# Down weights by quarters of the outputs, later turnings in the first unit, and more buffers for the last sums

## The diff under test

The down weights are laid out on the host by quarters of the 2048 outputs: a quarter's 11 chunks fill three strips (4, 4 and 3 chunks of 512 outputs), so a unit has 12 down strips, of which every third is loaded to 1536 columns when it is read directly. A routed tile does all its token blocks for one quarter, then for the next, and a strip's slot comes free as soon as its quarter is done. Its results go out as blocks of 128 x 512 through eight small buffers. Shared units keep their order of blocks. In the first unit the turnings of the next tile's tokens stand beside its last six pieces and no longer beside chunks 5 to 10. In the last unit the reloaded sums get buffers of their own: two in the old places, five in free slots of the ring, and the eighth block reuses one; two are loaded at chunk 4, five after the last up product, and VectorE adds the routed results two blocks ahead of the down products rather than one.

```diff
+NDN = 12
+NST = 2 * NCH + NDN
...
+    yq = [M.view(178432 + 2048 * r, 0, 128, 512, F32) for r in range(8)]
+    FREE = (NST * (NU - 1) + 2 * NCH + NDN) % RING
+    fin = [yst[0], yst[1]] + [M.view(R_W + 4096 * ((FREE + 2 * r) % RING), 0, 128, E, F32) for r in range(5)] + [yst[1]]
...
-    def halves_beside(u, c):
-        if u + 1 < NU and 5 <= c < 5 + HALF[u + 2] - HALF[u + 1]:
-            return [c - 5]
-        return []
+    def halves_beside(u, c, i):
+        nx = HALF[u + 2] - HALF[u + 1] if u + 1 < NU else 0
+        if is_shared(u):
+            k = 2 * c + i - (2 * NCH - nx)
+        else:
+            k = c - 5
+        return [k] if 0 <= k < nx else []
...
     def strip_freed(i):
-        u, k = i // 33, i % 33
+        u, k = i // NST, i % NST
         if k < 22:
             return (s_u if k % 2 else s_g), ITEM[u] + (k // 2 + 1) * len(pieces(u))
-        return s_dn, 4 * BLK[u + 1]
+        if is_shared(u):
+            return s_dn, 4 * BLK[u + 1]
+        return s_dn, 4 * BLK[u] + ((k - 22) // 3 + 1) * (places(u) // 128)
...
+    def filled(k):
+        return 1536 if k >= 22 and k % 3 == 0 else E
...
     def three_act():
+                if u == NU - 1 and c == 4:
+                    quarters_stored(act)
+                    for b in range(2):
+                        load_sums(b)
...
+            if u == NU - 1:
+                act.wait_ge(s_u, ITEM[NU])
+                for b in range(2, 7):
+                    load_sums(b)
+                for b in range(nb):
+                    act.wait_ge(s_ev, 4 * (BLK[u] + b + 1))
+                    act.dma_start(out=dout[b * 128:(b + 1) * 128, :], in_=fin[b]).then_inc(s_fs[b], 16)
+                    if b == 2:
+                        act.wait_ge(s_fs[1], 16)
+                        load_sums(7)
...
+            else:
+                for q in range(4):
+                    for b in range(nb):
+                        n, row = 4 * BLK[u] + q * nb + b, first_place(u) + b * 128
+                        act.wait_ge(s_ev, n + 1)
+                        act.dma_start(out=dys[row:row + 128, q * 512:(q + 1) * 512],
+                                      in_=yq[(n - Q0) % 8]).then_inc(s_sq[(n - Q0) % 8], 16)
...
     def three_pe():
-            for b in range(places(u) // 128):
-                for q in range(4):
-                    n = 4 * (BLK[u] + b) + q
-                    if n >= 3:
-                        pe.wait_ge(s_ev, n - 2)
-                    for c in range(NCH):
-                        j = 33 * u + 22 + c
-                        if b == 0 and q == 0:
-                            pe.wait_ge(*strip_here(j))
-                            pe.wait_ge(s_h, ITEM[u] + (c + 1) * len(pieces(u)))
-                        m = pe.matmul(PS(4 + n % 3), hid[:, c, b * 128:(b + 1) * 128],
-                                      ring[j % RING][:, q * 512:(q + 1) * 512], start=(c == 0), stop=(c == NCH - 1))
+            nb = places(u) // 128
+            order = [(b, q) for b in range(nb) for q in range(4)] if is_shared(u) else [
+                (b, q) for q in range(4) for b in range(nb)]
+            for m, (b, q) in enumerate(order):
+                n = 4 * BLK[u] + m
+                if n >= 3:
+                    pe.wait_ge(s_ev, n - 2)
+                for c in range(NCH):
+                    j = NST * u + 22 + 3 * q + c // 4
+                    if b == 0 and c % 4 == 0:
+                        pe.wait_ge(*strip_here(j))
+                    if m == 0:
+                        pe.wait_ge(s_h, ITEM[u] + (c + 1) * len(pieces(u)))
+                    mm = pe.matmul(PS(4 + n % 3), hid[:, c, b * 128:(b + 1) * 128],
+                                   ring[j % RING][:, (c % 4) * 512:(c % 4 + 1) * 512],
+                                   start=(c == 0), stop=(c == NCH - 1))
...
     def three_dve():
             if u == NU - 1:
                 combine(0)
+                combine(1)
...
-                if u == NU - 1 and b < 7:
-                    combine(b + 1)
+                    if u == NU - 1 and b < 6:
+                        combine(b + 2)
...
+def _host_dn(w):
+    a = np.zeros((4, 12, 128, 512), np.float32)
+    a[:, :NCH] = w.reshape(NCH, 128, 4, 512).transpose(2, 0, 1, 3)
+    return a.reshape(4, 3, 4, 128, 512).transpose(0, 1, 3, 2, 4).reshape(NDN, 128, E)
```

More of the change, by code:

```diff
@@ L68, in build_program @@
     dSGU = inp("shared_gu", [2, NCH, 2, 128, E]).ap()
-    dSDN = inp("shared_dn", [2, NCH, 128, E]).ap()
+    dSDN = inp("shared_dn", [2, NDN, 128, E]).ap()
     dRGU = inp("routed_gu", [NEXP * NCH * 2 * 128, E]).ap()
-    dRDN = inp("routed_dn", [NEXP * NCH * 128, E]).ap()
+    dRDN = inp("routed_dn", [NEXP * NDN * 128, E]).ap()
     dbias = inp("bias_kvqo", [1, 5120]).ap()
@@ L878, in build_program @@
     s_sto = [sem(f"rows_stored{r}") for r in range(2)]
+    s_sq = [sem(f"quarter_stored{r}") for r in range(8)]
     s_ga = [sem(f"places_loaded{r}") for r in range(S0 // 128)]
@@ L884, in build_program @@
     s_cb = sem("results_read")
+    s_fl = [sem(f"sums_reloaded{r}") for r in range(8)]
+    s_fs = [sem(f"output_stored{r}") for r in range(8)]
     s_rd = sem("logits_shifted")
@@ L892, in strip_freed, with quarters_stored @@
     def strip_freed(i):
-        u, k = i // 33, i % 33
+        u, k = i // NST, i % NST
         if k < 22:
             return (s_u if k % 2 else s_g), ITEM[u] + (k // 2 + 1) * len(pieces(u))
-        return s_dn, 4 * BLK[u + 1]
+        if is_shared(u):
+            return s_dn, 4 * BLK[u + 1]
+        return s_dn, 4 * BLK[u] + ((k - 22) // 3 + 1) * (places(u) // 128)
+    Q0, QN = 4 * BLK[1], 4 * BLK[NU - 1] - 4 * BLK[1]
+    def quarters_stored(engine):
+        for r in range(8):
+            engine.wait_ge(s_sq[r], 16 * ((QN + 7 - r) // 8))
     gu_bound = pool.to_reg(NEXP * 22 * 128 - 1)
-    dn_bound = pool.to_reg(NEXP * NCH * 128 - 1)
+    dn_bound = pool.to_reg(NEXP * NDN * 128 - 1)
+    def filled(k):
+        return 1536 if k >= 22 and k % 3 == 0 else E
     def strips_pool(lo, hi):
         for i in range(lo, hi):
-            u, k, r = i // 33, i % 33, i % RING
+            u, k, r = i // NST, i % NST, i % RING
             if i >= RING:
@@ L909, in strips_pool @@
                 rows = dSGU[v, k // 2, k % 2] if k < 22 else dSDN[v, k - 22]
-                pool.dma_start(out=ring[r], in_=rows).then_inc(s_f[r], 16)
+                w = filled(k)
+                pool.dma_start(out=ring[r][:, 0:w], in_=rows[:, 0:w]).then_inc(s_f[r], 16)
             elif TILE[u] < NEXP:
@@ L913, in strips_pool @@
                 rows = (dRGU[(e * 22 + k) * 128:(e * 22 + k + 1) * 128, :] if k < 22 else
-                        dRDN[(e * NCH + k - 22) * 128:(e * NCH + k - 21) * 128, :])
-                pool.dma_start(out=ring[r], in_=rows).then_inc(s_f[r], 16)
+                        dRDN[(e * NDN + k - 22) * 128:(e * NDN + k - 21) * 128, :])
+                w = filled(k)
+                pool.dma_start(out=ring[r][:, 0:w], in_=rows[:, 0:w]).then_inc(s_f[r], 16)
             else:
@@ L934, in three_pool @@
                     in_=xrow[p], in_offset=None).then_inc(s_sc, 16)
-        strips_pool(RING, 33 * NU)
-        last = BLK[NU - 1]
+        strips_pool(RING, NST * NU)
         pool.wait_ge(s_u, ITEM[NU - 1])
-        pool.wait_ge(s_sto[0], 16 * ((last + 1) // 2))
-        pool.wait_ge(s_sto[1], 16 * (last // 2))
+        quarters_stored(pool)
         for n in range(16):
@@ L970, in load, with load_sums @@
             act.dma_start(out=yst[n % 2], in_=src[b * 128:(b + 1) * 128, :]).then_inc(s_ld[n % 2], 16)
-        def store(dst, row, n):
-            act.wait_ge(s_ev, 4 * (n + 1))
-            act.dma_start(out=dst[row:row + 128, :], in_=yst[n % 2]).then_inc(s_sto[n % 2], 16)
+        def load_sums(b):
+            act.dma_start(out=fin[b], in_=dacc[b * 128:(b + 1) * 128, :]).then_inc(s_fl[b], 16)
         act.wait_ge(s_lg, 8)
@@ L992, in three_act @@
                     act.activation(out=sg[n % 2][:, 0:w], in_=PS(2 * (n % 2), 0, w), func=AF.Silu).then_inc(s_si, 1)
[L993 to L997, removed]
+                    for k in halves_beside(u, c, i):
+                        b, hf = k // 2, k % 2
+                        act.wait_ge(s_gt, HALF[u + 1] + k + 1)
+                        act.copy(out=xgT[(u + 1) % 2][:, 8 * hf:8 * hf + 8, b * 128:(b + 1) * 128],
+                                 in_=PB(7).rearrange("p (f t) -> p f t", t=128)).then_inc(s_gc, 1)
@@ L998, in three_act @@
             nb = places(u) // 128
             if u == NU - 1:
[L1000 to L1010, removed]
@@ L1011, in three_act @@
-        for r in range(2):
-            act.wait_ge(s_sto[r], 16 * ((BLK[NU] + 1 - r) // 2))
+                act.wait_ge(s_u, ITEM[NU])
[7 more added lines that the diff above has]
+                        load_sums(7)
+            elif u == 0:
+                for b in range(nb):
+                    act.wait_ge(s_ev, 4 * (b + 1))
```

(78 more changed lines are left out.)

## The program it belongs to

```python
x = x + attn(layernorm(x))       # 8 kv heads, 4 query heads each, d = 64, rope, causal
h = layernorm(x)
shared = silu(h @ Ws_gate) * (h @ Ws_up) @ Ws_down       # hidden 2 * 1408
scores = softmax(h @ W_g)                                # 8 experts
top_scores, top_idx = top_k(scores, 2)
out_e = (silu(h @ Wg[e]) * (h @ Wu[e])) @ Wd[e]          # hidden 1408, e = 0..7
x = x + sum of top_scores * out_(top_idx) + shared
```

## Where the time went without the edit

| of the slowest core | us or share |
|---|---|
| profiled execution's own time | 2904.59 us |
| its span | 2903.0 us |
| TensorE busy | 2487.8 us (86%) |
| matmuls of the gate and up products (L1041) | 1039.1 us busy, 57.7 us idle before |
| matmuls of the down products (L1068) | 540.0 us busy, 178.3 us idle before |
| VectorE, ScalarE, GpSimd busy | 971.2, 672.0, 449.1 us |
| granted TensorE clock, mean | 0.931 |
| strips of routed down weights, issue to landing | 52.3 us median, 88 of them |
| other cores' spans | 2833.4 to 2898.0 us |

### Its profile

How to read it: one execution, slowest core, us unless ns; L and a number is a source line. 1 busy time by engine, 2 the same in 40 slices (tenths; PEclk the granted TensorE clock), 3 DMA queues, 4 the chain that set the end, 5 groups by cost and what they waited for, 6 DMA issues and landing times.

```text
span 2903.0 us, 44222 instructions; the slowest of 8 cores (2833.4 to 2903.0 us)
## 1 busy us (share of the span) xinstructions
PE 2487.8 (86%) x16033; PEld 1350.0 (47%) x16033; DVE 971.2 (33%) x1792; ACT 672.0 (23%) x1105; POOL 449.1 (15%) x606
## 2 busy tenths in 40 slices
PE   3999889999988894997897887968969789779987
PEld 1444345555544442444563654636536465334433
DVE  3655688888766320120111101111111011101035
ACT  1330077777666210101010110101101111000000
POOL 3000100000000040002321332213223132111011
PEclk8999999999999897998898997989979899889998
DMA  9422391110011199759296592884948839999546
GB/s 200 131 67 40 81 268 46 38 38 16 23 38 70 41 216 236 128 204 181 58 186 135 109 187 68 164 156 81 195 102 152 153 82 192 192 170 189 134 155 250
DMA packets 118165, 375.29 MB, mean 129 GB/s; under 512 B 39876, under 2 KB 42180, under 8 KB 103108
## 3 DMA queue, kind: packets, MB, share of 16 engines
q0 software_dynamic: 88464, 219.32, 44.3%
q1 hardware_dynamic: 19704, 81.83, 8.2%
q10 hardware_dynamic: 9792, 71.31, 6.4%
HBM read 679.56 MB, written 94.37 MB: 267 GB/s over the span
## 4 chain that ended last, share of the span: by engine, by line
PE 65%; DMA 15%; another core or an unknown queue 7%; issue 5%; DVE 4%; ACT 2%; DVEq 1%; POOL 1%; SPq 0%; ACTq 0%; POOLq 0%
PE psum L1041 24%; PE psum L1068 16%; DMA arena<-routed_dn 10%; PE psum L389 4%; PE psum L598 4%; PE psum L553 3%; PE psum L533 3%; PE psum L568 2%; PE psum L358 2%; PE psum L370 2%; DVE arena L672 1%; DMA arena<-accs 1%; DMA arena<-x_tm 1%; DMA out_tm<-arena 1%
## 5 line engine op out<-in xcount | busy, mean ns | idle before, releaser
L1041 PE MATMUL psum<-arena 128*128 128x384 bf16 (+2 forms) x6336 | 1039.1, 325 | 57.7 <-issue 57.6
L1041 PEld LDWEIGHTS psum<-arena 128*128 128x128 bf16 x6336 | 625.3, 99 | 451.5 <-issue 78.4
L1068 PE MATMUL psum<-arena 128*128 128x512 bf16 x2288 | 540.0, 395 | 178.3 <-DMA arena<-routed_dn 152.6
L1068 PEld LDWEIGHTS psum<-arena 128*128 128x128 bf16 x2288 | 229.2, 100 | 483.5 <-issue 238.8
L1187 DVE TENSOR_TENSOR arena<-arena,psum 128x384 bf16<-128x384 bf16 (+2 forms) x198 | 106.8, 539 | 1029.9 <-PE psum L1041 919.5
L992 ACT ACTIVATE arena<-psum 128x384 bf16<-128x384 f32 (+2 forms) x198 | 94.9, 479 | 1384.3 <-PE psum L1041 1263.5
L672 DVE TENSOR_REDUCE arena<-psum 128x1 f32<-128x512 f32 (+1 forms) x608 | 371.0, 643 | 89.2 <-PE psum L536 45.9
L775 ACT ACTIVATE arena<-psum 128x512 bf16<-128x512 f32 x512 | 299.5, 597 | 118.9 <-PE psum L568 88.0
L1206 DVE COPY arena<-psum 128x512 f32<-128x512 f32 x144 | 99.6, 691 | 436.3 <-PE psum L1068 436.3
L533 PE MATMUL psum<-arena 128*128 128x512 bf16 (+1 forms) x608 | 220.1, 372 | 16.1 <-DVE arena L672 15.8
L553 PE MATMUL psum<-arena 128*128 128x512 bf16 x576 | 220.8, 383 | 8.1 <-ACT arena L775 7.3
(11 more groups left out here) (147 smaller groups left out, 1548.1 us busy)
## 6 DMA issues: line engine op xcount, KB each, us to landing
arena<-routed_gu POOLq DMA_DIRECT2D x176, 512.0 KB, 26.6
arena<-routed_dn POOLq DMA_DIRECT2D x88, 512.0 KB, 52.3
ys<-arena ACTq DMA_DIRECT2D x36, 1024.0 KB
arena<-x_tm SPq DMA_DIRECT2D x24, 1024.0 KB, 6.1
arena<-shared_gu POOLq DMA_DIRECT2D x44, 512.0 KB, 32.3
xs<-arena SPq DMA_DIRECT2D x1, 18432.0 KB, 106.6
arena<-xs SPq DMA_DIRECT2D x36, 512.0 KB, 15.5
arena<-shared_dn POOLq DMA_DIRECT2D x22, 512.0 KB, 75.3
```

The source lines that it names most:

```text
L1041: m = pe.matmul(PS(2 * (n % 2) + k, 0, w), ring[j % RING][:, f * 128:(f + 1) * 128], rhs, start=(f == 0), stop=(f == 15))
L1068: m = pe.matmul(PS(4 + n % 3), hid[:, c, b * 128:(b + 1) * 128], ring[j % RING][:, q * 512:(q + 1) * 512], start=(c == 0), stop=(c == NCH ...
```

## Timing with the edit

Change in run time: -5.7%.

The changed kernel takes 2749.37 us (median of 4 runs, 2740.27 to 2853.02); against the kernel before, the ratio is 0.943, 95% interval 0.934 to 0.952. The profiled execution took 2740.27 us, with a span of 2738.7 us on its slowest core, again core 7. Ratios leave out executions in which one die ran at a lower clock; medians do not.

A forecast was written before the change was run, and what follows sets the result against it. TensorE sets the expert part's pace but stops in three ways. Gains of 118 + 15 + 35 + 15 = 183 us take the profiled 2904.6 us to about 2722; 8 us added cost gives 2730 us, range 2675 to 2810.

The forecast's parts named there:

- down products that start with three strips: Routed tiles' down phase: by quarters, three strips are enough to start, and ring slots come free inside the phase.
- The waits for down strips: Routed tiles' first down group: TensorE's 152.6 us in 61 waits fall to 35 us, 118 us removed.
- needed a quarter of the tile later each: Routed tiles' down phase: strips after the first three are needed a quarter later each, with room for their loads.
- The clock: After the waits the granted clock is low, 0.86 against 0.91; fewer waits return perhaps 15 us.
- The first unit: The 40.1 us wait for scattered tokens, moved to the end of the first unit, should be covered: 35 us.
- The last unit: Two buffers force store, reload, add; removing this gives 24 us, counted as 15 because gathers, reloads and stores crowd together.
- Added cost: 108 more, smaller stores and one more, emptier strip per unit cost 8 us.
- the way in which the change could bring only some 40 us: If loads are bound by bytes everywhere, waits move to gate and up strips: about 2865 us; no separate chance given.

The follow-up runs named there:

- first four experiments: On one chip: changed kernel waiting for all 12 strips, 2863.07 us; with late freeing, 2819 to 2826; kernel before with the other two parts, 2869.69; changed kernel, early turnings, 2767.15.

## Afterwards

### Why the prediction was right, and where it was right by luck

The kernel was forecast at 2730 us (2675 to 2810) and took 2740 in the profiled execution (2749 median); the sum of gains was to be 175 us and was 164. That it came so close is in good part luck: the terms for the waits, the clock, the first unit and the added cost came out about 100 us worse together, and 88 us came from a place for which the forecast had no term. The mechanism that it named, down products that start with three strips, is right and is the largest part of the gain.

- **Main cause of the measured gain: the routed tiles by quarters, 120 to 130 of the 164 us.** With the other two parts alone the kernel took 2869.7 us, ratio 0.984 against 0.943 for the whole change. The quarters work in two ways, of which the prediction had one. A full tile's down products start when three strips are there: with a wait for all 12 put in, everything else kept, the kernel took 2863.1 us, and a down phase ran with a DMA share of 0.34 in place of 0.96. And the slots come free three at a time rather than all at the end: with late freeing put back, it took 2819 to 2826 us, through gaps in the overflow tiles on the cores of one die. The two costs, 120 and 80 us, do not add up to the gain. A wait for all 12 is stricter than the strip by strip start of the kernel before. And a core that is held up in its overflow tile finds more strips there afterwards: before the change the down phases took 523 to 532 us on the cores with gaps and 546 to 571 on those without. On cores without gaps the 14 routed tiles went from 1279 us on average to 1196, and the gaps had cost the other cores some 50 us net.
- **The waits for down strips, forecast to fall from 152.6 us to 35: mis-sized.** They fell to 94.3 us, and 11.6 us of waits for gate and up strips are new. The failing step was the picture that the later strips, "needed a quarter of the tile later each", would mostly be there by then. A quarter of a full tile is 33 matmuls, about 7 us (the phase took 29.1 us with hardly a wait). Its three strips are 1.44 MB in the slots and its three stores 0.79 MB; at the 185 GB/s that the changed kernel moved in such a phase, the next tile's tokens included, they are 12 us. So the loads go slower than the products, and four times 12 us are near the 45.2 us that the phase took: a tile that begins with a queue of strips outstanding waits in every quarter. With half of each routed down strip loaded, the waits fell to 8.9 us and the kernel took 2620 us; the order of the loads and the number of stores stood as they were, so what is left is a matter of bytes. These strips are read as float32 and land as bfloat16 (128 x 2048 elements land as 512 KB), so the 177 GB/s of a full tile's gate and up phase (DMA share 1.03) are more on the memory's side. By the trace's queues 8.1 MB of strips, 0.7 of tokens and 1.6 of stores moved in those 59.0 us, which makes an estimate of 313 GB/s read and written. The Trainium skill ("HBM Reference", Specifications (TRN2)) gives about 358 GB/s for a core while its neighbour streams too. The estimate is an eighth below that, and no run here shows whether the memory or the DMA engines set the rate; at a DMA share of 1.03 the trace shows no idle engine time to fill.
- **The clock, forecast to return 15 us beside those waits: it returned nothing there.** Outside the waits the routed down products took 377 us before (530.0 - 152.6) and 383 after (477.7 - 94.3). Waits that stood together in the first group now stand in all four quarters, and the granted clock of the down phase is 0.85. The forecast had read the clock from a stretch at 0.86; on core 7 that stretch holds 18.9 us at the lower level beside the waits and 13.7 us at it in the overflow tile, and only the second spell went, with the gaps. The Trainium skill ("TensorE: Matmul & The Clock Gate", Part 1: The HAM clock gate) states that idling throttles the array to 1.2 GHz; the trace agrees, with a granted clock of 0.85 in a down phase with waits and of 1.00 in the same phase without them.
- **Missing: 88 us in the gate and up products of the overflow tiles.** They went from 334.9 to 246.6 us. The profile before showed 57.7 us of idle time under "issue" in that group, for which the forecast had no term and gave no reason. It hung on 11 slots coming free at once: some 14 indirect loads back to back, and TensorE held up for some 13 us, on the cores of one die. With late freeing the gaps came back (57.7 us a tile against 41.1); with late freeing and small direct loads in place of the indirect ones they did not, at 2726 to 2731 us. Why one die only is struck stays open.
- **The first unit, forecast 35 us: 27.** The forecast placed the wait before the fifth of eleven chunks; the trace has it after the sixth (1110.3 to 1150.4 us), which changes nothing of the term. The wait of 40.1 us went down to 3.3, but the unit's down products took 84.9 us in place of 76.0, with 6.6 us of waits for VectorE. Put back, the early turnings cost 27 us (2767.15 us) and the down products took 76.0 us again.
- **The last unit, forecast 15 us: 15.5.** The round of store and reload is gone from the chain of work that ended last. The gathers of the routed results are what the chain shows in its place, 20.3 and 18.8 us in two steps, at a DMA share of 0.79:

```profile
2646.14 20.28 DMA arena<-ys,arena
...
2689.91 18.77 DMA arena<-ys,arena
```

- **Added cost, forecast 8 us for smaller stores and strips.** What came was 15.7 us in the gate and up products of the one full tile that follows a full tile directly, 57.2 us before and 72.9 after: its gate strips come late now. The prediction had named this as the way in which the change could bring only some 40 us: waits that move from the down strips to the gate and up strips. It is real in this one place, and it stood with halved down strips too (71.2 us). The cost of the 108 further stores was not separated. The packets of the queue that makes them, and some other transfers, took 6.4% of the 16 engines' span before and 7.5% after for the same 71.3 MB, some 20 us of all engines; but with halved down strips all the stores stand, and a full tile's down phase took 29.1 us.

### What to carry to other kernels

When the first product of a phase needs a whole set of weights, lay them out so that it needs a part, and ask of the rest whether it arrives faster than it is used; if not, the saving is what the idle stretch of the DMA engines allows, and no more. The next gain here may lie in bytes, or in the stretch in which the DMA engines still idle, the overflow tile's gate and up products with a share of 0.45, in which slots are held by loads that bring nothing; this was not tried. Idle time without a releaser is not fixed cost: look at what other engines do in those very microseconds, and on which cores it stands.

### What the runs showed of the hardware that was not expected

A burst of indirect loads that bring no rows can hold TensorE up. With 13 to 15 of them back to back on GpSimd, 1.26 us apart, an overflow tile's gate and up products (352 matmuls and the turnings beside them) took 53.5 to 60.0 us in place of 41.1, partly at the lower of the two clock levels. It struck the four cores of one die only, die 1 in the profiled execution of the kernel before and die 0 on the chip of the first four experiments, in each of the six overflow tiles; on the other die 22 such loads back to back did nothing. With groups of three to five such loads the six tiles took at most 255 us together, against 247 without any gap, and 33 direct loads of 16 x 64 elements left them at 247 to 248. Whether the number of small packets or GpSimd's time does it was not separated. A core held up so was not slower by the whole gap: in the kernel before it lost 77 to 88 us in its overflow tiles, but the 14 routed tiles as a whole took only some 50 us more than on a core without gaps, as its later waits for strips were shorter.
